# Reordering the prologue of a fused attention and mixture-of-experts kernel

### What is the reference?

```python
xn = layernorm(x)                                  # (1, 2048, 128), no gain or bias
# attention, one softmax over rows of 2048 keys
q, k, v = split(xn @ w_qkv.T)
a = softmax(q @ k.T * scale) @ v
a = swapaxes(a, 1, 2).reshape(1, 2048, 128) @ w_proj.T + b_proj
# experts
h = xn @ W_in + b_in
logits = h @ W_gate + b_gate
topv, topi = top_k(softmax(logits), 2); topv = topv / topv.sum(-1)
route = zeros.at[rows, topi].set(topv)
mid = relu(h @ W1[e] + b1[e]); eout = mid @ W2[e] + b2[e]
moe = sum over e of route[:, e] * eout[e]
out = x + a + (moe @ W_out + b_out)
```

### What was edited?

In the first 35 us the order of four programs changes. The [h | logits] projections take other banks (blocks 0 to 3: 4, 0, 0, 2, where it was 4, 0, 0, 0). TensorE makes the four transposes in a row, with 12, 2, 2 and 2 filler calls where it was 24, 4, 4 and 2 (each call makes two passes), then projection 0 and the query product, and its later order is pair 0, pair 1, projection 1, pair 2, pair 3, projection 2, projection 3, row of maxima; it was pair 0, pair 1, projection 2, pair 2, projection 3, pair 3, row of maxima, with projections 0 and 1 ahead of the query product. The row of maxima waits for three copies of `hl` instead of four, the third score step for the fourth. VectorE normalises all its tiles before the low parts, and aggregates the statistics of a block while the next ones arrive. ScalarE copies `hl` of block 3 after the row of maxima.

```diff
--- before.py
+++ after.py
@@ -212,7 +212,7 @@
 
 
         def hl_banks(r):
-            b = 4 if r == 0 else 0
+            b = (4, 0, 0, 2)[r]
             return ps[:, b:b + 2, 0:2 * HW].rearrange("p b (j n) -> p b j n", n=HW)
 
         def y_bank(t):
@@ -428,9 +428,8 @@
             xT_high(1)
             normalise(3)
             xT_high(2)
+            xT_high(3)
             hl_copy(0)
-            xT_high(3)
-            hl_copy(1)
 
             def q_high(g):
                 act.wait_ge(Z["q_done"], g + 1)
@@ -441,11 +440,12 @@
                 act.activation(q_hi[0:1, g % 2, 0:SIZE[g]], ps[0:1, MA, 0:SIZE[g]], ACT.Copy).then_inc(Z["row_ready"], 1)
 
             q_high(0)
+            hl_copy(1)
             hl_copy(2)
-            hl_copy(3)
             act.activation(wtab[:, :, 2 * DM + D:ER], ps[:, MB, 0:NE * HC].rearrange("p (e c) -> p e c", c=HC),
                            ACT.Copy).then_inc(Z["wT_copied"], 1)
             row(0)
+            hl_copy(3)
 
             def step(i):
 
@@ -545,12 +545,17 @@
                     dve.bn_stats(stats[:, j, :], x_sb[:, j, :]).then_inc(Z["ln_link"], 1)
                     count["ln"] += 1
 
+            def ln_aggregate(r):
+                dve.wait_ge(Z["ln_link"], TB * (r + 1))
+                for j in range(TB * r, TB * (r + 1)):
+                    last = dve.bn_aggr(mv[:, j, :], stats[:, j, :])
+                return last
+
             for r in range(NR):
                 ln_stats(r)
-            dve.wait_ge(Z["ln_link"], count["ln"])
-            for j in range(NT):
-                last = dve.bn_aggr(mv[:, j, :], stats[:, j, :])
-            link("ln", last)
+                if r >= 1:
+                    ln_aggregate(r - 1)
+            link("ln", ln_aggregate(NR - 1))
             link("ln", dve.tensor_scalar(veps[:, :], mv[:, :, 1], EPS, None, ALU.add))
             dve.tensor_scalar(newton[:, :], veps[:, :], -0.5, None, ALU.mult).then_inc(Z["ln_std_in"], 1)
             dve.wait_ge(Z["wT_copied"], 4)
@@ -579,10 +584,10 @@
             normalise(0)
             normalise(1)
             normalise(2)
-            xT_low(0)
             normalise(3)
             dve.wait_ge(Z["hw_hi_ready"], 1)
             dve.tensor_tensor(hw_lo[:, :], ps[:, UB, 0:HW], raw(hw_hi[:, :]), ALU.subtract).then_inc(Z["hw_lo_ready"], 1)
+            xT_low(0)
             xT_low(1)
             xT_low(2)
             xT_low(3)
@@ -818,9 +823,11 @@
 
             def project_in(r):
 
-                pe.wait_ge(Z["xT_lo"], max(r + 1, 2))
-                if r >= 2:
-                    pe.wait_ge(Z["hl_ready"], r)
+                pe.wait_ge(Z["xT_lo"], (1, NR, NR, NR)[r])
+                if r == 2:
+                    pe.wait_ge(Z["hl_ready"], 2)
+                if r == 3:
+                    pe.wait_ge(Z["max_read"], 3)
                 for j in range(TB * r, TB * (r + 1)):
                     at = slice(P * j, P * (j + 1))
                     dst = hl_banks(r)[:, j % TB // 2, j % 2, :]
@@ -856,17 +863,16 @@
                     last = pe.transpose(ps[:, MA, P * t:P * (t + 1)], neg_max[:, g % 2, t:t + 1].to_broadcast([P, P]), ident[:, 0:P])
                 last.then_inc(Z["row_done"], 1)
 
-            keep_warm(24)
+            keep_warm(12)
             xn_transpose(0)
-            keep_warm(4, 4)
+            keep_warm(2, 4)
             xn_transpose(1)
-            keep_warm(4, 4)
+            keep_warm(2, 4)
             xn_transpose(2)
+            keep_warm(2, 4)
+            xn_transpose(3)
             pe.wait_ge(Z["hw_lo_ready"], 1)
-            keep_warm(2, 4)
             project_in(0)
-            xn_transpose(3)
-            project_in(1)
             pe.wait_ge(Z["mm_lo_ready"], 1)
             pe.wait_ge(Z["xT_lo"], NR)
             q_project(0)
@@ -874,11 +880,12 @@
             pair(0, 0)
             pe.wait_ge(Z["hl_ready"], 1)
             pair(0, 1)
+            project_in(1)
+            pair(0, 2)
+            pair(0, 3)
             project_in(2)
-            pair(0, 2)
             project_in(3)
-            pair(0, 3)
-            pe.wait_ge(Z["hl_ready"], NR)
+            pe.wait_ge(Z["hl_ready"], 3)
             pe.wait_ge(Z["q_lo_ready"], 1)
             max_row(0)
 
@@ -888,6 +895,8 @@
                     pe.wait_ge(Z["row_ready"], g + 1)
                     pe.wait_ge(Z["q_lo_ready"], g + 1)
                 base = 0 if i < BASE_B else BASE_B
+                if i == 2:
+                    pe.wait_ge(Z["hl_ready"], NR)
                 if i >= base + 3:
                     pe.wait_ge(Z["pf_done"], i - 2)
                 q = q_hi[:, g % 2, 0:SIZE[g]], q_lo[:, g % 2, 0:SIZE[g]]
```

### What did one profiled run look like?

The page is one execution under the profiler, slowest core; times in us unless marked ns, Lnnn a source line. Parts: engine busy times, 40 slices in busy tenths (PEclk is TensorE's granted clock), DMA queues, the critical chain, the costliest instruction groups (busy, mean ns, idle before and its releaser), DMA issues.

```text
span 245.2 us, 4891 instructions
## 1 busy us (share of the span) xinstructions
PE 231.1 (94%) x1756; PEld 218.8 (89%) x1756; DVE 137.2 (56%) x330; ACT 111.8 (46%) x265; POOL 141.2 (58%) x163
## 2 busy tenths in 40 slices
PE   7798699799999999999999999999999989999994
PEld 7697487699999998899999999999989879899993
DVE  4954877464244252444544444444587786986652
ACT  2554233242333423435444444445556546656561
POOL 3109303898888860146655666565078888888800
PEclk9999979999999999999999999999999999999999
DMA  6799900101111113012222222221111111313111
GB/s 184 290 316 337 315 12 11 55 32 45 43 44 35 43 43 86 13 32 67 75 68 75 66 75 70 75 64 47 42 35 44 35 43 43 90 32 82 38 43 43
DMA packets 23047, 19.54 MB, mean 80 GB/s; under 512 B 3280, under 2 KB 19696, under 8 KB 22768
## 3 DMA queue, kind: packets, MB, share of 16 engines
q1 hardware_dynamic: 20000, 14.71, 19.8%
q0 software_dynamic: 2048, 4.20, 6.0%
q10 hardware_dynamic: 976, 0.33, 0.5%
HBM read 10.97 MB, written 8.26 MB: 78 GB/s over the span
## 4 chain that ended last, share of the span: by engine, by line
PE 78%; DVE 7%; POOL 6%; issue 3%; DMA 3%; ACT 2%; ACTq 1%; POOLq 0%; DVEq 0%
PE ps L1044 14%; PE ps L1030 14%; PE ps L910 11%; PE ps L848 5%; PE ps L789 5%; PE ps L790 5%; PE ps L791 5%; POOL wtab L380 5%; PE ps L797 3%; DVE part_max L598 3%; DMA w_raw<-in_L_attn_w_proj_dram 2%; PE ps L923 2%; PE ps L919 2%; PE ps L920 2%; PE ps L1018 2%
## 5 line engine op out<-in xcount | busy, mean ns | idle before, releaser
L343 POOL COPY wst<-wtab 128x1156 f32 x39 | 44.9, 1151 | 39.6 <-DVE y_sb L735 39.6
L455 ACT ACTIVATE pf<-ps 128x512 f32<-128x512 f32 x64 | 38.1, 595 | 35.8 <-PE ps L791 35.6
L598 DVE TENSOR_REDUCE part_max<-ps 128x1 f32<-128x1024 f32 x32 | 39.0, 1223 | 15.4 <-PE ps L848 15.2
L380 POOL DMA_INDIRECT wtab<-slots_out,slots x32 | 33.8, 1056 | 16.1 <-DMA slots_out<-y_sb 8.4
L353 POOL DMA_INDIRECT slots_in<-hl,slots x32 | 31.4, 983 | 20.0 <-DVE slots L674 13.0
L727 DVE TENSOR_SCALAR mid<-ps,wst 128x128 f32<-128x128 f32 x78 | 23.8, 347 | 32.7 <-PE ps L1030 32.7
L789 PE MATMUL ps<-q_hi,xnT_hi 128*128 128x256 f32 x128 | 41.5, 325 | 0.5 <-ACT q_hi L441 0.5
L1044 PE MATMUL ps<-wst,mid 128*128 128x128 f32 x312 | 41.3, 275 | 0.7 <-DVE x_sb L625 0.7
L1030 PE MATMUL ps<-xgT,wst 128*128 128x128 f32 x312 | 41.3, 275 | 0.0
L1044 PEld LDWEIGHTS ps<-wst,mid 128*128 128x128 f32 x312 | 38.0, 192 | 0.8 <-ACT mid L495 0.8
L1030 PEld LDWEIGHTS ps<-xgT,wst 128*128 128x128 f32 x312 | 38.0, 192 | 0.2
(11 more groups left out here) (145 smaller groups left out, 348.3 us busy)
## 6 DMA issues: line engine op xcount, KB each, us to landing
wtab<-in_L_ffn_W_dram SPq DMA_DIRECT2D x16, 256.0 KB, 6.2
xg<-slots_in SPq DMA_DIRECT2D x39, 64.0 KB, 1.9
slots_out<-y_sb SPq DMA_DIRECT2D x39, 64.0 KB, 1.5
slots_in<-wst SPq DMA_DIRECT2D x2, 1024.0 KB, 4.9
x_sb<-in_L_attn_x_dram SPq DMA_DIRECT2D x4, 256.0 KB, 4.9
out_dram<-x_sb SPq DMA_DIRECT2D x3, 256.0 KB, 2.5
wtab<-in_L_ffn_b_dram SPq DMA_DIRECT2D x1, 512.0 KB, 7.4
slots_in<-hl,slots POOLq DMA_INDIRECT x32
```

The lines of the kernel that those rows point to most:

```text
L343: pool.tensor_copy(wst[:, t % 4, :], wtab[:, bass.ds(experts[t], 1), :].rearrange("p a n -> p (a n)")).then_inc(Z["staged"], 1)
L380: pool.indirect_dma_start(out=z[:, j, c, :], out_offset=None, in_=slots_out, in_offset=bass.IndirectOffsetOnAxis(ap=slots[:, c, j:j + 1], ...
L455: act.activation(pf[:, i % 3, :], ps[:, st_bank(i), :], ACT.Exp).then_inc(Z["pf_done"], 1)
L598: dve.tensor_reduce(part_max[:, g % 2, m // 2, m % 2:m % 2 + 1], ps[:, b:b + 2, :], AX.XY, ALU.max).then_inc(Z["max_read"], 1)
```

### How long did it take before?

| | |
|---|---|
| median of 3 runs | 248.6 us (247.85 to 248.9) |
| the profiled execution's own time | 246.94 us |
| its span | 245.2 us |
| TensorE busy | 231.1 us (94%) |
| VectorE, ScalarE, GpSimd busy | 137.2, 111.8, 141.2 us |
| chain that ended last | PE 78%, DVE 7%, POOL 6%, issue 3%, DMA 3%, ACT 2% |
| mean granted TensorE clock | 0.993 |

### Did it help?

Run time went down by 1.2%.

The changed kernel took 244.28 us (median of 4 runs, 242.81 to 245.62), the kernel before 248.22 us (246.59 to 248.9; three of these four times are those of the table of before, the fourth is 246.59). The ratio is 0.9875 with a 95% interval of 0.9834 to 0.9917: faster by 1.25%. The forecast was 246.6 us with a range of 245.2 to 248.0, so the direction held, the size did not, and the time lies under the range.

What follows compares the result with a forecast made beforehand. The prediction took a chain, not one engine, to bound the first 36 us: TensorE's prefix products wait for VectorE's routing, then TensorE is nearly always busy. 248.6 - 2.9 (earlier prefix) + 0.9 (half clock) = 246.6 us, range 245.2 to 248.0.

Steps and rivals of the forecast that it cites:

- The base: Whole kernel before the change: its time taken as 248.6 us, from which the gain was subtracted.
- the gain: TensorE's prefix products: start at 31.3 us against 34.17, 2.9 us earlier, expected to reach the end.
- The routing's start: VectorE's fourteen small operations before the prefix products: start at 27.0 us against 29.85, after the last 0.62 us copy.
- That the chain ends in the routing: First 36 us: prefix products wait for VectorE's routing, which needs all four [h | logits] copies; no single engine limits.
- The clock: TensorE after idling about 3 us before the prefix: half clock costs up to 1.7 us in some executions, taken as 0.9.
- The way to a slower kernel: Thinned prologue and after prefix: half clock twice, 1.7 us each, routing only 2 us earlier; about 250.0 us; slower 0.04.

### Why the direction was right and the size wrong

**The main cause is the filler.** With the filler calls cut (12, 2, 2 for 24, 4, 4) and everything else as it was, the kernel took 244.27 us against 246.85, ratio 0.991 (0.988 to 0.994); with the whole change it took 244.28 and 244.29 us on two occasions. With the new order and the old filler it took 247.56 us, not less than before. The filler products, 5.4 us of them, stood in TensorE's program ahead of the first transpose and ended at 15.05 us, though the first block was normalised at about 12.5. What stood behind them up to the prefix products (TensorE's first products that need the routing) came later by that.

**What the order earns, and where it went.** The order brings the prefix products forward by only 0.4 us with the old filler (34.17 to 33.74) and by 1.7 us with less of it (32.00 to 30.30): only when the filler no longer holds the first transposes do the waits count that the order removes. But TensorE then idles for 2.8 us beside VectorE's routing, and in most executions the granted clock falls to half afterwards, on work that is now on the path. With filler in that gap and nothing else changed, the clock stayed at 1.0 in all four executions and the time was 242.66 us, 1.6 us less. So order and half clock cancel each other nearly to the tenth.

**Which terms of the sum failed.** The forecast was 248.6 us for the kernel before, less 2.9 us that the prefix products come earlier, plus 0.9 us for half clock: 246.6 us. With what was measured it reads 246.6 - 3.9 + 1.6 = 244.3 us. The base was 2.0 us too high and the gain 1.0 us too small; the half clock, 0.7 us too small, took back a part of that. The mechanism was right, the sizes were not.

**The base: 248.6 us was high.** In two later timings, on two chips, the kernel before took 246.85 and 246.6 us, while the changed kernel took 244.29 against the first timing's 244.28. So by medians the first timing shows 3.9 us and the later one 2.3 us of gain; that the first figure equals the 3.9 us at the prefix products is chance, for 1.6 us of half clock stand against those. The page before had a warning: its profiled execution took 246.94 us, less than any of the three timed runs, and the prediction took its base from the timed runs and its rows from the profile. A forecast of -2.0 us from 246.85 would have given 244.85. What held the kernel before at 247.85 to 248.9 us in its first three runs is open: none of its 30 later runs exceeded 247.8, and the clock of those first runs isn't known.

**The routing's start: mis-sized by 1.0 us.** The prediction had it at 27.0 us, and the gain of the prefix products behind it at 2.9 us; measured were 25.97 and 3.9. It made the way there too long in two places. The query product, which opens the first maxima, came at 17.11 and not at 17.8 us. One reason is that the sum took the old times of normalising. ScalarE began it at 11.28 us where it was 11.67: with the statistics aggregated at the end it began at 11.65 to 11.67 in three kernels, with the statistics aggregated block by block at 11.28 to 11.38 in four, and at 11.54 in one where the weights landed later (8.26 us against 8.00 to 8.10). So the last transpose started at 15.16 and not at 15.6 us. The second place is the stretch from the end of the last projection to the routing (row of maxima and two copies): 1.24 us (24.73 to 25.97) where the prediction had 1.5.

**The new order by halves.** Up to the query product the new kernel is 4.9 us ahead (22.04 to 17.11), from there to the routing it is 1.05 us slower (8.86 against 7.81). Both lengths are the same with the other filler: 8.86 us in the new order with the old filler, 7.81 in the old order with less. So the late half of the reordering, which puts the projections and the last copy behind the maxima, costs the routing 1.05 us, and the early half and the filler win. With the last copy put first the routing began at 25.49 us, so about 0.5 of the 1.05 us is that copy; the rest was not taken apart.

**That the chain ends in the routing: right.** The prediction let TensorE's prefix products wait for the routing and the routing for the last [h | logits] copy. 2.7 us of extra TensorE work ahead of the prefix products moved them from 30.30 to 30.38 us only, and the last copy put first moved them to 29.81.

**The clock: right in kind, too small, and seen on one side only.** The prediction charged the changed kernel 0.9 us on average. Its ten executions fall into three groups: three at a mean clock of 0.999 to 1.0 took 242.49 to 242.81 us, five at 0.991 to 0.993 took 244.16 to 244.43, two at 0.986 took 245.62 and 245.74. A step is about 1.5 us, and the mean of the steps is (5 x 1.5 + 2 x 3.0) / 10 = 1.35 us. The kernel before was charged nothing, on the ground that its half clock lay behind the routing's wait; but in its own profile it reached past the start of the prefix products by 0.8 us, worth about 0.4, and 10 of its 30 later runs stood at 0.984 to 0.986 and took about 1.1 us more, on average 0.4 us. By means the net of the steps is 1.0 us, near the 0.9 that was charged, by luck; between medians, which is what the forecast compares, it is 1.6. The way to a slower kernel that the prediction named, half clock already in the thinned prologue, did not come: the clock was 1.00 from 9 to 29 us in both profiles of the changed kernel.

The granted clock in these rows knows two levels, 1.00 and 0.50 (2.4 and 1.2 GHz), with values between only where a change falls into a stretch, and the same program at the same instruction times within 0.1 us changes at about 31.4 us in one execution and at 29.6 in another. The Trainium skill, page "TensorE: Matmul & The Clock Gate", section "What's actually happening", says that the clock takes only two values and that the hardware's watching runs freely and isn't restarted by the kernel; by that rule, the traces agree.

### What carries over to other kernels?

Filler products that keep a clock up are worth their place only where the engine would wait anyway; look for the first real instruction behind them and for when its operands were ready, and cut the filler to that. (Whether still less filler would do here was not run.) When a reordering brings work forward up to a wait on another engine, the idle time gathers at that wait and the clock may fall behind it: 16 filler calls fewer among the first transposes, and 12 more in the gap before the prefix products, each made this kernel faster (the latter by 1.6 us). Look at the granted clock of several executions of both kernels before charging it to one of them, and compare executions of equal clock. And before adding a gain read from rows to a median, see that the profiled execution's own time agrees with that median.

### What did the runs show that was not expected?

- Half clock behind the prefix products costs about half its length: the tails from the prefix products to the end were 210.5 us where none lay behind them (less filler alone, the gap filled, the last copy first), 212.1 with 3.4 us of it (the changed kernel; the new order with the old filler has the same tail) and 213.6 with 6.1 us of it (the changed kernel's second profile).
- Half clock came behind short gaps too. In the kernel before it followed idle times of 1.6 and 0.5 us a short while apart, the mean clock was 0.993 or less in 27 of 30 runs, and filling the first gap kept the mean clock at 0.998 or more in ten of ten executions; with 2.06 us of idle time in one piece it fell in four of six, with 2.8 us in seven of ten.
- Nearly all of the changed kernel's spread of 1.3% (242.49 to 245.74 us) went with this: within a group of equal clock its times lie within about 0.3 us, and with the gap filled the four times lay within 0.2 us.
